# The routed expert layer of a two-layer transformer: every expert on every row, or each expert on its own rows

**Trace summary.** The page is one execution under the profiler, slowest core; times in us unless marked ns, Lnnn a source line. Parts: engine busy times, 40 slices in busy tenths (PEclk is TensorE's granted clock), DMA queues, the critical chain, the costliest instruction groups (busy, mean ns, idle before and its releaser), DMA issues. The chain is left out here.

```text
span 2920.0 us, 40045 instructions
## 1 busy us (share of the span) xinstructions
PE 2578.8 (88%) x14180; PEld 1171.0 (40%) x14180; DVE 2170.9 (74%) x3944; ACT 1431.3 (49%) x1856; POOL 895.4 (31%) x894
## 2 busy tenths in 40 slices
PE   4827999999999999999999699999996777768898
PEld 2501222222222222222222466666663455445565
DVE  3958999999999999999998244444432666669886
ACT  2404777777777777777778122222221554522221
POOL 2821231241323113231322222222223443423333
PEclk8957999999999999999999899999997888889999
DMA  8382041231413133041101300000000000000000
GB/s 160 124 150 42 29 76 38 50 59 33 71 31 69 36 58 59 25 79 31 31 16 49 140 22 22 22 22 22 1 0 19 1 1 1 1 33 13 15 13 17
DMA packets 97830, 122.75 MB, mean 42 GB/s; under 512 B 17985, under 2 KB 80065, under 8 KB 96865
## 3 DMA queue, kind: packets, MB, share of 16 engines
q1 hardware_dynamic: 96160, 114.93, 16.8%
q0 software_dynamic: 1088, 4.19, 1.3%
q10 hardware_dynamic: 384, 1.05, 0.3%
HBM read 87.82 MB, written 31.52 MB: 41 GB/s over the span
## 5 line engine op out<-in xcount | busy, mean ns | idle before, releaser
L598 DVE TENSOR_REDUCE b_max<-b_ps_m 128x1 f32<-128x512 f32 x2048 | 1318.6, 685 | 64.1 <-PE b_ps_m L644 53.4
L574 ACT ACTIVATE b_p<-b_ps_s 128x1024 f32<-128x1024 f32 x1024 | 992.5, 1021 | 359.8 <-PE b_ps_s L665 359.6
L678 PE MATMUL b_ps_o<-b_p,v_all 128*17 128x512 f32 x4096 | 539.5, 599 | 7.6 <-POOL b_p L541 7.6
L665 PE MATMUL b_ps_s<-b_q,b_k 99*128 99x512 bf16 (+3 forms) x2432 | 536.4, 349 | 0.8 <-ACT b_p L574 0.2
L644 PE MATMUL b_ps_m<-b_mk,b_mq 64*128 64x512 bf16 x2048 | 410.2, 396 | 99.1 <-DVE b_max L598 67.6
L541 POOL TENSOR_TENSOR b_p<-b_p,b_e 128x512 f32<-128x512 f32 (+1 forms) x304 | 320.0, 1070 | 515.7 <-ACT b_p L574 503.4
L644 PEld LDWEIGHTS b_ps_m<-b_mk,b_mq 64*128 64x128 bf16 x2048 | 101.6, 93 | 722.7 <-DVE b_max L598 658.8
L931 DVE SCALAR_TENSOR_TENSOR x_all<-c_ps_o,c_we,x_all 128x256 f32<-128x256 f32 x256 | 123.8, 484 | 294.3 <-PE c_ps_o L1023 294.3
L665 PEld LDWEIGHTS b_ps_s<-b_q,b_k 99*128 99x128 bf16 x2432 | 187.3, 98 | 247.9 <-ACT b_p L574 113.5
L819 POOL TENSOR_TENSOR c_hidden<-c_relu 128x512 f32<-128x512 f32 x144 | 149.3, 1039 | 416.8 <-ACT c_relu L848 416.8
L848 ACT ACTIVATE c_relu<-c_ps_h 128x512 f32<-128x512 f32 x144 | 86.0, 597 | 368.3 <-PE c_ps_h L1015 286.5
(11 more groups left out here) (219 smaller groups left out, 2436.7 us busy)
## 6 DMA issues: line engine op xcount, KB each, us to landing
b_q<-qk_parts SPq DMA_DIRECT2D x384, 64.0 KB
qk_parts<-a_parts SPq DMA_DIRECT2D x32, 384.0 KB, 2.9
b_k<-qk_parts SPq DMA_DIRECT2D x48, 256.0 KB, 9.4
b_mk<-qk_parts SPq DMA_DIRECT2D x64, 128.0 KB, 5.3
attention_out<-b_o SPq DMA_DIRECT2D x32, 256.0 KB, 2.7
c_o<-attention_out SPq DMA_DIRECT2D x8, 1024.0 KB, 5.0
b_mq<-qk_parts SPq DMA_DIRECT2D x56, 128.0 KB, 8.3
c_w<-in_w SPq DMA_DIRECT2D x2, 2304.0 KB, 13.8
```

Of the source, the lines that this page charges most:

```text
L574: act.activation(pp[:, n % RING], ps_s[:, pi], ACT.Exp).then_inc(s_exp, 1)
L598: dve.tensor_reduce(mx4[:, u % 2, row, kc:kc + 1], ps_m[:, slot_of(n) % MAXBUF], AX.X, ALU.max).then_inc(s_red, 1)
L665: last = pe.matmul(ps_s[:, pi, h, lo:hi], kk[:, g % 2, 2 * pi + h, kt * P:(kt + 1) * P], qq[:, u % 2, side, 2 * pi + h, lo:hi], start=True ...
L678: last = pe.matmul(ps_o[VW * j:VW * j + VR, :], k.v_all[:, g // NG * KT + kt, g % NG * HG + j], pp[:, (2 * t + j // 2) % RING, j % 2], sta ...
```

**Starting point.**

| What | Value |
|---|---|
| Median of three runs | 2917.0 us |
| The profiled execution's own time, and its span | 2921.78 us, 2920.0 us |
| TensorE busy in the span, mean granted clock | 2578.8 us (88%), 0.945 |
| First transfer of the expert phase issued | at 1618.43 us |
| First products of the experts, first and last start | 1649.7 and 2210.5 us |

**Task.**

```python
logits = jnp.einsum('btd,ed->bte', x, gate_w)            # x is layer-normalised, 8 experts
_, idx = jax.lax.top_k(logits + lb_bias, K)              # K = 2
w = jax.nn.sigmoid(jnp.take_along_axis(logits, idx, axis=-1))
w = w / (jnp.sum(w, axis=-1, keepdims=True) + 1e-06)
onehot = jax.nn.one_hot(idxf, E, dtype=wf.dtype)
we = jnp.einsum('nke,nk->ne', onehot, wf)                # zero for the six experts not chosen
hidden = jnp.square(jax.nn.relu(jnp.einsum('nd,ehd->neh', xf, w1)))
expert_out = jnp.einsum('neh,edh->ned', hidden, w2)
moe_out = jnp.einsum('ned,ne->nd', expert_out, we)
sh = jnp.square(jax.nn.relu(jnp.einsum('btd,hd->bth', x, cfc)))
shared = jnp.einsum('bth,dh->btd', sh, cproj)            # the shared expert, for every row
return moe_out + shared
```

**Modification.** The dense stages of all chunks come first, in ten overlapping slots: chunk s is projected while chunk s-1 is gated and, for the first five chunks, the shared expert runs on chunk s-2. A triangular matrix and running sums give each chosen row its place in its expert's list; GpSimd scatters the normalised rows to that place in DRAM (two batches, of five and three chunks) and puts zeros behind each list. VectorE works out from the counts which expert and which rows each of 47 + 31 tiles has. The tiles then run through a pipeline of four slots: load, turn, first product with the expert's number from a register, relu and square, turn, second product, store. GpSimd gathers each row's two outputs back and VectorE adds them with the row's weights. The shared expert on the last three chunks follows the tiles. The first two phases also clear their semaphores at their end.

```diff
+def clear_semaphores(nc, sems):
+    with nc.Block() as block:
+        @block.sync
+        def _(sp):
+            for s in sems:
+                sp.sem_clear(s)
...
+        ctx.callback(clear_semaphores, nc, sems)
...
+    SPLIT = 5
+    BATCHES = ((0, SPLIT), (SPLIT, NC))
+    KEPT = 5
+    TILES = [(hi - lo) * TPC * TOPK + NE - 1 for lo, hi in BATCHES]
+    ROWS = [(hi - lo) * CH + P for lo, hi in BATCHES]
+    NT = sum(TILES)
+    LAST = 3
+    XRING, YRING, GRING, HRING = 6, 4, 8, 4
...
+            def load_tile(n):
+                b, i = batch_tile(n)
+                if n >= XRING:
+                    sp.wait_ge(s_tx, START + n - XRING + 1)
+                row = sp.value_load(tile_r[0:1, b, i:i + 1], min_val=0, max_val=NE * ROWS[b])
+                sp.dma_start(xg[:, n % XRING], XS[b][bass.ds(row, P), :]).then_inc(s_xg[n % XRING], 16)
+            def store_tile(n):
+                b, i = batch_tile(n)
+                sp.wait_ge(s_ye, START + n + 1)
+                sp.dma_start(YS[b][i * P:(i + 1) * P, :], ye[:, n % YRING]).then_inc(s_ys[n % YRING], 16)
...
+            for b, (lo, hi) in enumerate(BATCHES):
+                first = sum(TILES[:b])
+                sp.wait_ge(s_list, START + b + 1)
+                for r in range(HRING):
+                    sp.wait_ge(s_sc[r], 16 * TOPK * TPC * len(range(r, hi, HRING)))
+                sp.wait_ge(s_zs[b], 16 * (NE + 1))
+                if b == 0:
+                    for n in range(XRING):
+                        load_tile(n)
+                for n in range(first, first + TILES[b]):
+                    m = n + XRING
+                    if tile(m) and batch_tile(m)[0] == b:
+                        load_tile(m)
+                    if n - LAST >= 0:
+                        store_tile(n - LAST)
+                    if b == 0 and n == TILES[0] - 1:
+                        for r in range(HRING):
+                            sp.wait_ge(s_sc[r], 16 * TOPK * TPC * len(range(r, NC, HRING)))
+                        sp.wait_ge(s_list, START + 2)
+                        sp.wait_ge(s_zs[1], 16 * (NE + 1))
+                        for m in range(TILES[0], TILES[0] + XRING):
+                            load_tile(m)
+            for n in range(NT - LAST, NT):
+                store_tile(n)
...
+            def scatter(c):
+                pool.wait_ge(s_pos, START + c + 1)
+                pool.wait_ge(s_xhat, START + (c + 1) * TPC)
+                for i in range(TOPK):
+                    for t in range(TPC):
+                        pool.indirect_dma_start(XS[batch(c)], bass.IndirectOffsetOnAxis(ap=pos[:, c, i, t:t + 1], axis=0),
+                                                xh[:, c % HRING, t], None).then_inc(s_sc[c % HRING], 16)
+            def clear(b):
+                pool.wait_ge(s_zi, START + b + 1)
+                for e in range(NE + 1):
+                    pool.indirect_dma_start(XS[b], bass.IndirectOffsetOnAxis(ap=zi[:, b, e:e + 1], axis=0), zero[:, :], None).then_inc(s_zs[b], 16)
+            def gather(m):
+                c, i, t = gathers[m]
+                if m >= GRING:
+                    pool.wait_ge(s_cb, START + m - GRING + 1)
+                pool.indirect_dma_start(gt[:, m % GRING], None, YS[batch(c)], bass.IndirectOffsetOnAxis(ap=outp[:, c, i, t:t + 1], axis=0)).then_inc(s_g[m % GRING], 16)
...
+            for s in range(NC + 2):
+                if s + 1 < NC:
+                    add_bias(s + 1)
+                if s >= 2:
+                    scatter(s - 2)
+                    for b, (lo, hi) in enumerate(BATCHES):
+                        if s - 2 == hi - 1:
+                            clear(b)
+            for b in range(2):
+                pool.wait_ge(s_list, START + b + 1)
+                for r in range(YRING):
+                    pool.wait_ge(s_ys[r], START + ring_count(sum(TILES[:b + 1]), YRING, r))
+                for m in range(b * NG0, len(gathers) if b else NG0):
+                    gather(m)
...
+            def normalise(c):
+                act.wait_ge(s_nr, START + c + 1)
+                if c >= HRING:
+                    act.wait_ge(s_sc[c % HRING], 16 * TOPK * TPC * (c // HRING))
+                for t in range(TPC):
+                    act.activation(xh[:, c % HRING, t], k.x_all[:, c, t], ACT.Identity, bias=nmr[:, t:t + 1], scale=rstd[:, t:t + 1]).then_inc(s_xhat, 1)
...
+            def copy_xe(n):
+                act.wait_ge(s_tx, START + n + 1)
+                act.wait_ge(s_he, count(n - 1))
+                act.activation(xe[:, n % 2], ps_t[:, n % 2, 0:D], ACT.Copy).then_inc(s_xe, 1)
+            def squares_e(n):
+                act.wait_ge(s_he, START + n + 1)
+                act.activation(re[:, n % 2], ps_h[:, n % 2, 0:D], ACT.Relu).then_inc(s_re, 1)
+                act.wait_ge(s_te, count(n - 1))
+                act.wait_ge(s_re, START + n + 1)
+                act.activation(he[:, n % 2], re[:, n % 2], ACT.Square).then_inc(s_se, 1)
...
+            for n in range(NT + LAST):
+                if tile(n - 1):
+                    squares_e(n - 1)
+                if tile(n):
+                    copy_xe(n)
...
+            def choose(c):
+                st = gates[c]
...
+                for t in range(TPC):
+                    st.wait()
+                    ins = dve.tensor_tensor(cum[:, place(c) + t + 1], cum[:, place(c) + t], mask[:, t], ALU.add)
+                    st.mark(ins)
...
+                dve.memset(small[:, :], 0.0).then_inc(s_mask, 1)
...
+            def rows(c):
+                st = gates[c]
+                dve.wait_ge(s_rank, START + c + 1)
+                st.mark(dve.tensor_tensor(rk[:, :, :], ps_g[:, 1, 0:TPC * NE].rearrange("p (t e) -> p t e", e=NE),
+                                          base[:, batch(c)].unsqueeze(1).to_broadcast([P, TPC, NE]), ALU.add))
...
+            def tile_list(b):
+                lo, hi = BATCHES[b]
+                T, J = TILES[b], (hi - lo) * TPC
...
+                ls.wait()
+                ls.mark(dve.scalar_tensor_tensor(out=shift[:, :], in0=first[:, :], scalar=float(P), in1=base[:, b], op0=ALU.mult, op1=ALU.subtract))
+                ls.wait()
+                ls.mark(dve.tensor_tensor(ohs[:, 0:n], oh[:, lo:hi].rearrange("p c i t e -> p (c i t) e"),
+                                          shift[:, :].unsqueeze(1).to_broadcast([P, n, NE]), ALU.mult))
+                ls.wait()
+                ls.mark(dve.tensor_reduce(moved[:, 0:n], ohs[:, 0:n], AX.X, ALU.add))
+                ls.wait()
+                ls.mark(dve.tensor_tensor(outf[:, 0:n], moved[:, 0:n], posf[:, lo:hi].rearrange("p c i t -> p (c i t)"), ALU.add))
+                ls.wait()
+                ls.mark(dve.tensor_copy(outp[:, lo:hi].rearrange("p c i t -> p (c i t)"), outf[:, 0:n]))
+                ls.mark(dve.tensor_copy(tile_e[:, b, 0:T], ef[:, 0:T]))
+                ls.wait()
+                dve.memset(small[:, :], 0.0).then_inc(s_list, 1)
...
+            def copy_he(n):
+                dve.wait_ge(s_te, START + n + 1)
+                dve.wait_ge(s_oe, count(n - 1))
+                dve.tensor_copy(hTe[:, n % 2], ps_g[:, n % 2, 0:D]).then_inc(s_hTe, 1)
+            def copy_ye(n):
+                dve.wait_ge(s_oe, START + n + 1)
+                dve.wait_ge(s_ys[n % YRING], START + 16 * (n // YRING))
+                dve.tensor_copy(ye[:, n % YRING], ps_a[:, n % 2, 0:D]).then_inc(s_ye, 1)
+            def combine(m):
+                c, i, t = gathers[m]
+                dve.wait_ge(s_acc, START + min(c + 1, KEPT if m < NG0 else NC) * TPC)
+                dve.wait_ge(s_g[m % GRING], 16 * (m // GRING + 1))
+                if i:
+                    dve.wait_ge(s_cb, START + m - TPC + 1)
+                dve.scalar_tensor_tensor(out=k.x_all[:, c, t], in0=gt[:, m % GRING], scalar=wk[:, c, i, t:t + 1], in1=k.x_all[:, c, t],
+                                         op0=ALU.mult, op1=ALU.add).then_inc(s_cb, 1)
+            lns = [Steps(dve, s_dve, LNS, c) for c in range(NC)]
...
+            for s in range(NC + 2):
+                if s < NC:
+                    attention_out(s)
+                if 0 <= s - 1 < NC:
+                    choose(s - 1)
+                if 0 <= s - 2 < KEPT:
+                    accumulate(s - 2)
+                if s < NC:
+                    add(s)
+                    statistics(s)
+                if 0 <= s - 1 < NC:
+                    weights(s - 1)
+                if s < NC:
+                    scales(s)
+                if 0 <= s - 1 < NC:
+                    rows(s - 1)
+                    if s == BATCHES[batch(s - 1)][1]:
+                        tile_list(batch(s - 1))
+            done = 0
+            for n in range(NT + LAST):
+                if tile(n - 2):
+                    copy_he(n - 2)
+                if tile(n - 3):
+                    copy_ye(n - 3)
+                if n >= TILES[0] + LAST + 4 and done < NG0:
+                    combine(done)
+                    done += 1
```

(271 more changed lines are left out.)

352 lines of the change are left out of this document (158 added, 194 removed).

**After the run.** Run time went down by 3.9%.

The changed kernel takes 2804.28 us (median of four runs, 2802.14 to 2808.18) where the kernel before takes 2918.92 us: a ratio of 0.9612 with an interval of 0.9593 to 0.9632, 114.6 us less. The profiled execution spans 2803.5 us, with a mean granted clock of 0.921 against 0.945.

A forecast was written before the change was run, and what follows sets the result against it. TensorE was taken as the expert phase's limit before. From about 1625, 175 + 251 + 53 us end near 2104 instead of 2217; 113 us go, some 20 return, giving 2825 us, range 2775 to 2895.

The forecast's parts named there:

- 465 us of TensorE's busy time: Expert phase: nine experts on eight chunks make 523 us of TensorE; keeping only the shared expert removes 465 us.
- the dense stages lose their cover: Dense stages: no longer hidden under routed experts, so priced as slots of their own, 175 us in all.
- Start and dense stages, 175 us from 1625: Dense stages: five slots at 22 us, three at 16 to 17, some 14 for last gates and tile list.
- 21 us for a lone chunk: Dense stages of the kernel before: one uncovered chunk runs from 1628.51 to 1649.85, the row behind the slot estimates.
- Tiles, 81 slots at 3.1 us: Tile loop: three passes at 0.4 us, 0.92 us of product and handoffs give about 3.1 us a slot, 251 us.
- the 2.36 us that the prediction gave TensorE alone for a tile: Tile loop: two products of 0.92 us and four transposes at 0.13 us on TensorE.
- End, 53 us: Phase end: three shared-expert chunks, 28 us, then combines behind the gathers, about 25 us more.
- 20 us held back for what no row prices: Clearing semaphores, register loads on TensorE's queue and indirect transfers should return some 20 us of the gain.
- the strongest way to the other side: Tile loop: register loads stop TensorE's queue, slots take 4.6 us; with dense slots of 24 us, about 2950 us; slower 0.09.

**Why the prediction was right, and where its sum was not.**

**The cause.** The kernel is 114.6 us faster (2918.92 to 2804.28 us) because the price of the routed experts fell from 346.0 to 240.3 us. With the eight routed experts left out, the kernel before took 2567.77 us instead of 2913.81; the changed kernel without its tiles took 2564.02 instead of 2804.28. Bare of routed experts, the two kernels are within 3.8 us, less than the spread of their runs, so the new order of the dense stages, with its lists and scatters, won next to nothing. (346.0 - 240.3 + 3.8 is 109.5 us and not 114.6, since the median of the kernel before was 2913.81 us in the seven runs taken with the experiments and 2918.92 us in the four beside the result.)

**Where the other 350 us went.** The prediction took 465 us of TensorE's busy time out, and said that the dense stages lose their cover. Both are so. TensorE was full before (79.63 us of 80), but 119 us of the routed work had covered the dense stages, and taking it out gave only 346 us. Of the 240 us that went back in, 204 are the tile loop, 29 the longer end with its combines (59.7 us against 31.1 without tiles) and 6 a longer gap to the next phase.

**The sum came out by luck: its errors cancel.** The prediction put the end of the phase near 2104 us, and it is at 2100.66. Its terms were:

- *Start and dense stages, 175 us from 1625: too small by 37.* The prediction gives no reason for 1625, which is where the first transfer now starts (1624.46); the first turn starts at 1632.91, because the transfers take 8.5 us first. The sum left that out, though the trace before shows 10 us for the same. The slots took 204.2 us, 29 more than the estimate. Of the five with the shared expert, estimated at 22 us, four are 23 to 24 us and one is 30, since the next chunk waits 6.6 us longer while VectorE makes the first list of tiles, which the sum left out. Of the three without it, estimated at 16 to 17 us, the two at the start are 16.6 and 18.0 us and the third 22.1. The last gates and the second list take 23.0 us where 14 were estimated.
- *Why the slots are long.* With less work between the waits, TensorE's granted clock falls, to a mean of 0.61 in the third slot without the shared expert, between the two levels of 1.2 and 2.4 GHz, and its operations stretch: the projection takes 5.72 us instead of the 3.62 it takes beside a shared expert. With unused products filling the waits, the same projection took 3.67 us, that slot 17.1 us, the dense stages 186.7 us and the kernel 2779.94 us. So of the 29 us the filling won 17.5 back, and the clock is worth at least that; the lists and the last slot it did not shorten. The Trainium skill, "TensorE: Matmul & The Clock Gate", section "Part 1: The HAM clock gate", says that "the default state is throttled, and activity releases the throttle"; the traces agree, 0.61 in that slot and 0.91 in the same slot filled. The prediction priced the slots with no clock in the sum: its products came from a stretch at 1.00, and its one row of bare dense stages, 21 us for a lone chunk, from one at 0.74. This is the step of the prediction that failed.
- *Tiles, 81 slots at 3.1 us: too large by 47.* The mechanism was right, a loop of product, relu, square, copy of the next tile and product; its size was not. A slot is 2.47 us: product to relu 1.16, relu to square 0.48, square to copy 0.32, copy to product 0.51. The three passes take 0.38, 0.42 and 0.36 us, near the 0.4 estimated; the handoffs, for which the sum left about 1 us, come to about 0.4. With the copy moved from ScalarE to VectorE the slot fell to 2.17 us and the kernel to 2779.3 us, so it is this loop and not TensorE that sets the slot of 2.47 us. (2.17 us is also less than the 2.36 us that the prediction gave TensorE alone for a tile.)
- *End, 53 us: 59.7 us.* The three shared chunks take 36.8 us (to 2077.8) where 28 were estimated: their mean clock is 0.86, and TensorE waits 4.68 us for VectorE, which is still adding combines of the first batch. The combines behind them take 22.9 us where 25 were estimated: the last 16 gathers, which may start only as combines free their buffers, follow one another at 1.26 us.
- *20 us held back for what no row prices: about 1.* The phase's first transfer comes 6.0 us later than before, but the start at 1625 covered that. Of the 6.0 us some 2.1 are there at the second phase's first transfer, and 3.8 come between that phase's last store and this phase's first transfer. Both are places where semaphores are now cleared; what the clearing alone costs was not tried. The gap behind the phase is 6.3 us longer, and the rest of the kernel 4.9 us shorter, for a reason that stays open. The register loads, the strongest way to the other side, cost nothing that shows: with the copy on VectorE, TensorE ran its tile loop at 2.17 us a slot with them on its queue.

So the forecast of 2825 us was 21 us above the result: 37, -47 and 7 us of error come to -3, and nearly all of the rest is the reserve that was not needed. What was sound is the account of what goes and what comes back; that the sizes added up was luck.

**What to carry to other kernels.**

When the work of the engine that sets the time is cut, ask what that work had been hiding, and leave it out in a run: here an estimated 465 us of busy time were worth 346. Stages that come out into the open are to be priced at the granted clock they will have, not at the one they had under cover, and products that nobody reads can be worth their place. In a software pipeline, follow the loop from one tile to the next across the engines; moving one link off an engine that holds three of them took 12% off each slot.

**What the runs showed of the hardware.**

- An indirect transfer of 128 rows of 1 KB holds GpSimd for about 0.95 us, with 0.30 us between two. The timeline of the end of the phase shows the last two gathers, the last combine and the next phase's first transfer:

```profile
2096.07 0.95 POOL L951 DMA_INDIRECT c_gt<-expert_outs,c_out_pos  x1 [0.30 <-issue]
...
2097.33 0.95 POOL L951 DMA_INDIRECT c_gt<-expert_outs,c_out_pos  x1 [0.30 <-issue]
...
2100.18 0.48 DVE L1212 SCALAR_TENSOR_TENSOR x_all<-c_gt,c_weights,x_all 128x256 f32<-128x256 f32 x1 [0.82 <-DMA c_gt<-expert_outs,c_out_pos]
2109.55 0.34 SPq L1492 DMA_DIRECT2D d_ident<-in_ident  x1
```

  The last gather is issued at 2097.33 and its combine starts at 2100.18, 2.85 us later; in a row they come 1.26 us apart. The Trainium skill, "DMA: Bandwidth & Descriptors", section "Anatomy of one DMA — SWDGE (gpsimd) path", gives 2.0 us plus bytes over 436e3 for one transfer, an estimate of 2.3 us for these 131,072 bytes. The trace is above it, with a median of 2.8 us from issue to landing, and the pitch of 1.26 us is not to be had from that sum.
- The gap behind the phase was 8.9 us with tiles and gathers (2100.66 to 2109.55) and 3.0 us without. What of them holds the engines there was not tried and stays open.
- One register load a tile, of the expert's number, left no gap that shows on TensorE in a loop of 2.17 us.
